# Two gate matrices summed by GpSimd, and all other sums moved inside the first attention

## The chip, the cores and the metric

One Trainium2 chip, 8 cores. Each core has TensorE (PE) for products, VectorE (DVE), ScalarE (ACT) and GpSimd (POOL) for the rest, and SyncE (SP), which issues the transfers here. All cores run the same program: two cores share a sample, each computes all keys and values of it and half of the rows of the output. The metric is the device time of the slowest core, in microseconds (us); lower is better.

## The reference, cut to what matters

Two layers. Before each layer a vector c is turned into six modulation vectors of 512: shift, scale and gate for the attention, and the same for the feed-forward part.

```python
mod = (_silu(L0_c) @ L0_wmod).reshape(4, 6, 1, -1)        # L0_wmod is 512 x 3072
sa, ca, ga, sb, cb, gb = (mod[:, i] for i in range(6))
ga = (2 * (ga >= 0) - 1) * jnp.maximum(jnp.abs(ga), 0.25)  # gb alike
h = _layernorm(x) * (1 + ca) + sa
x = x + ga * attention0(h, ...)                            # 8 heads, 512 x 512 scores each
h = _layernorm(x) * (1 + cb) + sb
x = x + gb * ffn0(h, ...)
# the second layer: the same with L1_c, L1_wmod, attention1 and ffn1
```

So there are 12 products of a vector with a 512 x 512 matrix. The kernel computes each as a sum over the rows of the matrix, weighted with silu(c).

## The kernel before

**Modulation.** A matrix comes as four chunks of 128 rows, 128 x 512 numbers each, 1 MB in all, into one of two slots of `wmod` (RING = 2). An engine forms `wsum` = sum over the four chunks of chunk times a column of `silu`: one `tensor_scalar` (L764) and three `scalar_tensor_tensor` (L767) on VectorE, four "parts" (`mod_part`, L753). `wsum` has two halves, used in turn. TensorE then adds up the 128 rows with a product: `modulation` (L982, four products with one column) for shifts and scales, `gate_sum` (L992, one product with `fours`) for gates. ScalarE copies the result out of PSUM; a gate is then bounded by GpSimd in four operations (`bounded_gate`, L417) and multiplied into the output weights (`gated`, L432).

The twelve matrices are numbered n = 0 to 11 in the order mod0.0, mod0.1, gate0.0, gate0.1, mod0.3, mod0.4, mod1.0, mod1.1, gate1.0, gate1.1, mod1.3, mod1.4. Three rules tie them:

- the transfer of matrix n waits until matrix n - 2 is summed (`load_mod`, L323, on SP's queue, where the transfers behind it wait too: those of the feed-forward weights behind n = 5, wk, wq, wv and wo of the second layer behind n = 8);
- the first part of matrix n waits until TensorE has done the product of matrix n - 2, `filled(dve, MOD_JOBS[n - 2])` at L763, since it overwrites that half of `wsum`;
- TensorE's product of matrix n waits for its sum (`s_msum`).

**The first attention.** 32 units (8 heads, 4 blocks of keys), counted u = 0 to 31 on TensorE, which works in the order of the code. A unit is one product of keys by queries (job e0.u, banks K0 and K1, L1089), ahead of it in time one or two products of queries by keys whose row maxima are needed (x0.n, n = 0 to 31, banks X0, X1 and X2 in turn, L1071), and the values products of the unit two back (four with 256 columns, L1103). `ahead0` (L131) says how far the x0 go: x0.16 and x0.17 are issued in unit 5, x0.18 in unit 6, x0.19 in unit 7, and then one each: x0.20 in unit 8, x0.24 in 12, x0.28 in 16, x0.31 in 19. ScalarE takes the exponential of e0.u (L605). VectorE takes the maxima of x0.n (`tensor_reduce`, L809), which frees the bank of x0.(n + 3), and behind each reduction from x0.12 on it does one part of a weight matrix. After x0.7, x0.15, x0.23 and x0.31 it splits the maxima (L749, L751), which TensorE turns (`mx0`, L1079, in units 3, 6, 14 and 22).

The table `BETWEEN0` (L66) says in which unit TensorE and ScalarE do a modulation job, at the unit's end:

```python
BETWEEN0 = [(3, "mx", 1), (6, "mx", 2), (7, "gate", 0, 0), (11, "gate", 0, 1), (14, "mx", 3), (15, "mod", 0, 3),
            (19, "mod", 0, 4), (22, "mx", 4), (23, "mod", 1, 0)]
```

VectorE's list of parts is made from the same table: 20 parts behind x0.12 to x0.31 (matrices n = 2 to 6), and 8 more behind the loop (mod1.1 and gate1.0, n = 7 and 8).

**Behind the attention.** TensorE ends the values (six with 256 columns into A, then 16 into K2). VectorE makes four small constants, then for each half of the tokens a reciprocal (L842) and a product into `oT0` (L844). TensorE multiplies `oT0` by wo0 (y0.0 to y0.3, L1176; y0.0 and y0.2 have the residual added by a product with `ident`, L1174), VectorE and GpSimd make the statistics of the normalisation (L706, L708, L409 to L415), ScalarE and VectorE the normalised tiles, and TensorE turns them (`turned`, L1026). Ahead of `turned(1)` stands mod1.1, behind it gate1.0 (L998), then the products with war (L1204).

## Time and profile before

| | |
|---|---|
| median of 3 runs | 261.19 us (258.95 to 261.34) |
| profiled execution, slowest core | 257.8 us (cores: 248.8 to 257.8) |
| TensorE busy | 229.4 us, 89% |
| VectorE busy | 171.4 us, 66% |
| GpSimd busy | 109.7 us, 43% |
| ScalarE busy | 94.9 us, 37% |
| moved by DMA | 22.97 MB, mean 89 GB/s |

The profiled execution is one of its own, with hardware records of every instruction; its span is that of the slowest core from its first to its last instruction. "Busy" of TensorE is modelled and is not work at full speed. The chip grants TensorE a clock that the profile shows as a fraction: 1.00 is 2.4 GHz, 0.50 is 1.2 GHz. In the rows below "start us, us" are start and duration, `x4` four instructions drawn together (the duration is then that of the whole stretch), and `[2.98 <-DVE oT L844]` the idle time of the engine before the row and what ended it.

### The profile page before, as it was taken

Reading aid. Unit: us, or ns where it says so; the run is one execution under the profiler, and the core shown is the slowest. Engines: PE = TensorE matmul, PEld = TensorE weight load, DVE = VectorE, ACT = ScalarE, POOL = GpSimd, SP = SyncE. Lnnn points to the kernel's source line nnn. Section 1 sums busy time; section 2 is a strip of 40 time slices with the busy share of each in tenths; the row PEclk is TensorE's granted clock in tenths of the full one; section 3 lists DMA queues with packets and bytes.
Section 4 is the critical chain, followed back from the end, with each engine's and each line's share of the span. In section 5 each row is a group of like instructions: output and inputs, shape, how many; then the busy total and the mean of one; then the engine's idle time right before and its main releaser. Section 6 shows DMA issues by size and latency. Waiting matters only on the chain. (4 is left out here: it accounts for less than half of the span.)

```text
span 257.8 us, 3161 instructions; the slowest of 8 cores (248.8 to 257.8 us)
## 1 busy us (share of the span) xinstructions
PE 229.4 (89%) x1092; PEld 167.8 (65%) x1092; DVE 171.4 (66%) x375; ACT 94.9 (37%) x166; POOL 109.7 (43%) x125
## 2 busy tenths in 40 slices
PE   0769988999989599988979849999989999999995
PEld 0756756878878349856648737576656565548782
DVE  5972578999694983597732786679675940495442
ACT  7322572544446023300334412556435466202010
POOL 8520000099999333591599999000820000002800
PEclk9985999999999965999999967999999999999999
DMA  5989300467619970002930000600000000000002
GB/s 112 285 201 322 146 0 1 150 199 252 204 23 298 281 294 2 0 4 45 369 74 0 3 0 0 203 4 0 0 0 3 0 1 0 3 0 0 4 0 81
DMA packets 15214, 22.97 MB, mean 89 GB/s; under 512 B 1949, under 2 KB 5021, under 8 KB 15198
## 3 DMA queue, kind: packets, MB, share of 16 engines
q1 hardware_dynamic: 15198, 22.77, 28.5%
q8 instruction: 9, 0.15, 0.2%
q14 instruction: 7, 0.06, 0.1%
HBM read 21.72 MB, written 0.52 MB: 86 GB/s over the span
## 5 line engine op out<-in xcount | busy, mean ns | idle before, releaser
L668 ACT ACTIVATE PR<-K 128x512 f32<-128x512 f32 (+2 forms) x48 | 24.8, 524 | 22.5 <-PE K L1311 22.2
L1329 PE MATMUL X<-PR,vals 128*128 128x512 f32 (+3 forms) x96 | 32.5, 442 | 0.1
L767 DVE SCALAR_TENSOR_TENSOR wsum<-wmod,silu,wsum 128x512 f32<-128x512 f32 x36 | 31.7, 881 | 1.0
L409 POOL TENSOR_TENSOR vareps<-mv,epscol 128x1 f32<-128x1 f32 x14 | 2.8, 202 | 65.3 <-DVE mv L708 65.3
L1309 PE MATMUL K<-QS,KS 128*128 128x512 f32 (+2 forms) x48 | 25.8, 545 | 0.0
L605 ACT ACTIVATE PR<-K 128x512 f32<-128x512 f32 x32 | 19.1, 597 | 13.9 <-PE K L1089 13.3
L423 POOL TENSOR_SCALAR gsign<-gate 128x512 bf16<-128x512 f32 x4 | 8.5, 2117 | 36.0 <-ACT gate L538 36.0
L809 DVE TENSOR_REDUCE mcol<-X 128x1 f32<-128x512 f32 x32 | 21.5, 684 | 2.0 <-PE X L1071 1.9
L1288 PE MATMUL X<-KS,QS 96*128 96x512 f32 (+1 forms) x64 | 20.6, 392 | 1.4 <-DVE mcol L930 0.8
L930 DVE CUSTOM_DVE_ANT_0 war<-X,maskq 128x384 f32<-128x384 f32 (+3 forms) x32 | 15.0, 488 | 7.9 <-PE X L1288 7.8
L912 DVE RECIPROCAL sums<-X 64x256 f32<-64x256 f32 x6 | 10.6, 1760 | 13.3 <-PE X L1329 13.0
L1089 PE MATMUL K<-QS,KS 128*128 128x512 f32 x32 | 17.9, 558 | 1.4 <-issue 0.7
L1103 PE MATMUL A<-PR,vals 128*128 128x256 f32 x64 | 18.8, 380 | 0.0
L930 DVE CUSTOM_DVE_ANT_0 wqk<-X,maskq 128x512 f32<-128x512 f32 (+3 forms) x32 | 15.0, 488 | 5.1 <-PE X L1288 5.0
L1103 PE MATMUL K<-PR,vals 128*128 128x256 f32 x64 | 17.9, 378 | 0.0
L1329 PEld LDWEIGHTS X<-PR,vals 128*128 128x128 f32 x96 | 15.6, 193 | 2.5 <-issue 1.0
L563 ACT ACTIVATE QS<-T 32x512 fp32r<-32x512 f32 (+1 forms) x17 | 10.0, 590 | 19.0 <-PE T L1298 11.0
L1014 PE MATMUL K<-ident 128*128 128x128 f32 x44 | 8.5, 362 | 7.6 <-DVE fours L780 7.6
L1288 PEld LDWEIGHTS X<-KS,QS 96*128 96x128 f32 x64 | 11.7, 206 | 3.6 <-DVE mcol L930 2.7
L1103 PEld LDWEIGHTS A<-PR,vals 128*128 128x128 f32 x64 | 12.1, 190 | 2.5 <-ACT PR L605 0.2
L559 ACT ACTIVATE PR<-x,shifts,rstd 128x512 f32<-128x512 f32 x10 | 8.1, 813 | 14.9 <-POOL shifts L415 14.9
L1103 PEld LDWEIGHTS K<-PR,vals 128*128 128x128 f32 x64 | 12.1, 189 | 1.7
(261 smaller groups left out, 538.4 us busy)
## 6 DMA issues: line engine op xcount, KB each, us to landing
wmod<-in_wmod SPq DMA_DIRECT2D x10, 1024.0 KB, 7.7
wmod<-in_wmod SPq DMA_DIRECT2D x8, 256.0 KB, 7.8
x<-in_x SPq DMA_DIRECT2D x4, 256.0 KB, 5.2
wbase<-in_wbase SPq DMA_DIRECT2D x1, 1024.0 KB, 12.8
wq<-in_wq SPq DMA_DIRECT2D x1, 1024.0 KB, 10.9
wo<-in_wo SPq DMA_DIRECT2D x1, 1024.0 KB, 14.9
wbase<-in_wW SPq DMA_DIRECT2D x1, 1024.0 KB, 7.7
wq<-in_wQK SPq DMA_DIRECT2D x1, 1024.0 KB, 5.5
```

Of the source, the lines that this page charges most:

```text
L563: act.activation(dst, src, ACT.Copy).then_inc(drain(job), 1)
L605: act.activation(PR[:, h % 2, kt * N:(kt + 1) * N], bank(f"e0.{u}")[:, :], ACT.Exp).then_inc(drain(f"e0.{u}"), 1)
L668: act.activation(PR[:, kh % 2, o:o + w], bank(f"e1.{u}")[:, 0:w], ACT.Exp, scale=HD1 ** -0.5)\
L767: dve.scalar_tensor_tensor(out=wsum[:, n % 2, :], in0=w, scalar=f, in1=wsum[:, n % 2, :], op0=ALU.mult, op1=ALU.add).then_inc(s_mstep if c ...
L809: dve.tensor_reduce(mcol[:, s % 2, k, qt:qt + 1], bank(job)[:, :], AX.X, ALU.max, negate=True)\
L912: dve.reciprocal(sums[:, own], bank(job)[HALF:P, own]).then_inc(drain(job), 1)
L930: dve.tensor_tensor_reduce(out=junk[n % 2][:, o:o + w], in0=bank(job)[:, o:o + w], in1=maskq[:, N - w:N], scale=-1.0, scalar=BIG, op0=ALU. ...
L1089: pe.matmul(bank(job)[:, :], KS[:, h, kt * P:(kt + 1) * P], QS0[:, h // 2, :], start=True, stop=True)\
L1103: mm = pe.matmul(bank(job)[:, 0:N // 2], vals[:, at:at + P], PR[:, h % 2, o:o + N // 2], start=(h == 0 and kt == 0), stop=(h == H0 - 1 and ...
L1288: mm = pe.matmul(bank(job)[:, o:o + w], QS[0:STACK, g, pr, tq, :], KS[0:STACK, 2 * g + k, 0:w], start=True, stop=True)
L1309: pe.matmul(dst, KS[:, kh, kt * P:(kt + 1) * P], QS[:, g, pr:pr + n_pr, kt:TT, :], start=True, stop=False)
L1329: mm = pe.matmul(bank(job)[:, kt * P:N], vals[:, at:at + P], PR[:, kh % 2, o:o + 2 * KW[kt]], start=(j == 0 and kt == 0), stop=(j == HEADS ...
```

## The change

GpSimd forms the sums of gate0.0 and gate0.1 (n = 2 and 3, `BY_POOL`) as soon as their transfers have landed, ahead of `bounded_gate(0, 0)`: per matrix four products of a chunk with a column of `silu` broadcast over 512 (the first into `wsum`, three in place into `wmod`), then three additions into `wsum`. `summed` lets TensorE and SP wait for the right engine's sum. VectorE's list of parts loses these 8, and the remaining 20 of the first two layers' list (n = 4 to 8) take the 20 places behind x0.12 to x0.31. The 8 parts behind the loop are gone. TensorE and ScalarE do the jobs earlier, and mod1.1 and gate1.0 move from `turned(1)` into the attention. gate1.0 overwrites `gate[:, 0]`, so ScalarE waits for `wo0` being gated, as before.

```diff
-BETWEEN0 = [(3, "mx", 1), (6, "mx", 2), (7, "gate", 0, 0), (11, "gate", 0, 1), (14, "mx", 3), (15, "mod", 0, 3),
-            (19, "mod", 0, 4), (22, "mx", 4), (23, "mod", 1, 0)]
+BETWEEN0 = [(2, "gate", 0, 0), (3, "mx", 1), (6, "mx", 2), (7, "gate", 0, 1), (10, "mod", 0, 3), (14, "mx", 3), (15, "mod", 0, 4),
+            (19, "mod", 1, 0), (22, "mx", 4), (23, "mod", 1, 1), (27, "gate", 1, 0)]
+BY_POOL = (2, 3)
...
+        def summed(eng, n):
+
+            if n in BY_POOL:
+                eng.wait_ge(s_psum, BY_POOL.index(n) + 1)
+            else:
+                eng.wait_ge(s_msum, n + 1 - sum(m < n for m in BY_POOL))
...
-                sp.wait_ge(s_msum, n - RING + 1)
+                summed(sp, n - RING)
...
+            def mod_product(n):
+
+                f = silu[:, n // 6 * CH:n // 6 * CH + CH]
+                i = BY_POOL.index(n)
+                gp.wait_ge(ld_mod[n % RING], 16 * (n // RING))
+                filled(gp, MOD_JOBS[n - 2])
+                for c in range(CH):
+                    w = wmod[:, n % RING, c, :]
+                    gp.tensor_tensor(w if c else wsum[:, n % 2, :], w, f[:, c:c + 1].to_broadcast([P, D]), ALU.mult).then_inc(s_pstep, 1)
+                for c in range(1, CH):
+                    gp.wait_ge(s_pstep, i * (2 * CH - 2) + CH + c - 1)
+                    gp.tensor_tensor(wsum[:, n % 2, :], wsum[:, n % 2, :], wmod[:, n % RING, c, :], ALU.add)                        .then_inc(s_pstep if c < CH - 1 else s_psum, 1)
...
+            gp.wait_ge(s_silu, 3)
+            for n in BY_POOL:
+                mod_product(n)
             bounded_gate(0, 0)
...
             normalised(1, x)
-            modulation(1, 1)
             for c in (0, 2):
                 modulated(1, c)
-            gate_sum(1, 0)
...
-            parts += [(1, kind, c) for kind in (1, 2) for c in range(CH)]
+                     for _, what, layer, kind in [job for job in BETWEEN0 if job[1] != "mx"][len(BY_POOL):] for c in range(CH)]
...
-            for part in parts:
-                mod_part(*part)
-
...
-            modulation(1, 1)
             turned(1)
-            gate_sum(1, 0)
```

Where the sums and products stand:

| matrix | first part behind, before | after | needs the product of | which stands in unit, before | after |
|---|---|---|---|---|---|
| gate0.0 (n = 2) | x0.12 | GpSimd | mod0.0 | ahead of the loop | ahead of the loop |
| gate0.1 (3) | x0.16 | GpSimd | mod0.1 | ahead of the loop | ahead of the loop |
| mod0.3 (4) | x0.20 | x0.12 | gate0.0 | 7 | 2 |
| mod0.4 (5) | x0.24 | x0.16 | gate0.1 | 11 | 7 |
| mod1.0 (6) | x0.28 | x0.20 | mod0.3 | 15 | 10 |
| mod1.1 (7) | behind the loop | x0.24 | mod0.4 | 19 | 15 |
| gate1.0 (8) | behind the loop | x0.28 | mod1.0 | 23 | 19 |

TensorE in units 7 and 8, after: x0.19 (bank X1), the values products, gate0.1's product (L1018), then unit 8 with x0.20, which needs bank X2 read, that is the reduction of x0.17.

```order
L1109 MATMUL K1<-QS,KS 128x512 [waits read_K1]
L1091 MATMUL X1<-KS,QS 128x512 [waits read_X1]
L1123 MATMUL A<-PR,vals 128x256 [waits read_K1]
L1123 MATMUL K2<-PR,vals 128x256
L1018 MATMUL T<-wsum,fours 128x512 [waits read_T,pool_mod_summed]
L1109 MATMUL K0<-QS,KS 128x512 [waits read_K0,read_T]
L1091 MATMUL X2<-KS,QS 128x512 [waits read_X2,read_K1,read_K0]
L1123 MATMUL A<-PR,vals 128x256 [waits read_K0]
```

Before, gate0.1's product (L998) stood in unit 11, behind x0.23 and ahead of x0.24 (bank X0):

```order
L1089 MATMUL K1<-QS,KS 128x512 [waits read_K1]
L1071 MATMUL X2<-KS,QS 128x512 [waits read_X2]
L1103 MATMUL A<-PR,vals 128x256 [waits read_K1]
L1103 MATMUL K2<-PR,vals 128x256
L998 MATMUL T<-wsum,fours 128x512 [waits read_T,mod_summed]
L1089 MATMUL K0<-QS,KS 128x512 [waits read_K0]
L1071 MATMUL X0<-KS,QS 128x512 [waits read_X0,read_K1,read_K0]
```

The product moved four units ahead, and waits for GpSimd's sum in place of VectorE's.

VectorE at x0.15 to x0.18, after. Its rows inside the loop are the same as before, only the matrices differ: the `TENSOR_SCALAR` behind x0.16 (bank X1) now begins mod0.4 and waits, in `full_T`, for gate0.1's product; behind it stands the reduction of x0.17 (X2).

```order
L791 SCALAR_TENSOR_TENSOR wsum<-wmod,silu,wsum 128x512 [waits mod_step]
L832 TENSOR_REDUCE mcol<-X1 128x1 [waits full_X1]
L788 TENSOR_SCALAR wsum<-wmod,silu 128x512 [waits full_T,ld_mod1]
L832 TENSOR_REDUCE mcol<-X2 128x1 [waits full_X2]
L791 SCALAR_TENSOR_TENSOR wsum<-wmod,silu,wsum 128x512 [waits mod_step]
```

VectorE at the end of the loop, before, from the split of the last maxima to the first reciprocal:

```order
L749 CAST mpad<-mcol 128x4x2 [waits read_X1,full_T,read_X0,read_X2]
L751 TENSOR_TENSOR mpad<-mcol,mpad 128x4x2 [waits max_high]
L767 SCALAR_TENSOR_TENSOR wsum<-wmod,silu,wsum 128x512 [waits mod_step]
L764 TENSOR_SCALAR wsum<-wmod,silu 128x512 [waits full_T,ld_mod1]
L767 SCALAR_TENSOR_TENSOR wsum<-wmod,silu,wsum 128x512 [waits mod_step] x3
L764 TENSOR_SCALAR wsum<-wmod,silu 128x512 [waits full_T,ld_mod0]
L767 SCALAR_TENSOR_TENSOR wsum<-wmod,silu,wsum 128x512 [waits mod_step] x3
L831 CAST identb<-ident 128x128 [waits ld_consts]
```

And after:

```order
L773 CAST mpad<-mcol 128x4x2 [waits read_X1,full_T,read_X0,read_X2]
L775 TENSOR_TENSOR mpad<-mcol,mpad 128x4x2 [waits max_high]
L791 SCALAR_TENSOR_TENSOR wsum<-wmod,silu,wsum 128x512 [waits mod_step]
L851 CAST identb<-ident 128x128 [waits ld_consts]
L852 CAST maskk<-maskk_f 128x128
L854 CAST emapf<-emap 128x15 [waits ld_ffn0]
```

The eight parts behind the last one of the loop are gone.

## Rows read from the trace of the kernel before

**Rows 1.** The cores view: span and mean granted TensorE clock.
```profile
core 1: 257.8 us, clock 0.954
core 7: 253.3 us, clock 0.966
```
**Rows 2.** Timeline of VectorE, core 1, behind the attention: start, duration, operation.
```profile
83.02 4.10 DVE L767 SCALAR_TENSOR_TENSOR wsum<-wmod,silu,wsum 128x512 f32<-128x512 f32 x3
...
88.25 1.76 DVE L842 RECIPROCAL sums<-A 64x256 f32<-64x256 f32 x1
...
92.63 0.68 DVE L706 BATCH_NORM_STATS2 st<-X 128x6 f32<-128x512 f32 x1
```
**Rows 3.** Timeline of TensorE, core 1, the same stretch.
```profile
83.06 3.62 PE L1103 MATMUL K<-PR,vals 128*128 128x256 f32 x16
...
90.52 1.98 PE L1176 MATMUL X<-wo,oT 65*128 65x512 f32 x4 [2.98 <-DVE oT L844]
...
104.10 1.02 PE L998 MATMUL T<-wsum,fours 128*128 128x512 f32 x2
```
**Rows 4.** Windows: busy by engine, clock, DMA share; core 1, then core 4.
```profile
92.00:98.00 6.00, 6.00 (x14) 2.92 (x12) 4.47 (x11) 2.86 (x5) 3.03 (x9) 0.56 0.55 207
...
75.00:87.00 12.00, 10.24 (x34) 8.78 (x34) 11.13 (x11) 3.35 (x7) 9.35 (x7) 0.57 0.47 131
```
**Rows 5.** Timelines of core 7: normalisation's first row, gate1.0's product behind the turning.
```profile
91.76 0.68 DVE L706 BATCH_NORM_STATS2 st<-X 128x6 f32<-128x512 f32 x1
...
98.75 1.02 PE L998 MATMUL T<-wsum,fours 128*128 128x512 f32 x2
```
**Rows 6.** Timeline of TensorE, core 1, in the loop.
```profile
49.31 1.02 PE L998 MATMUL T<-wsum,fours 128*128 128x512 f32 x2
...
51.31 0.58 PE L1089 MATMUL K<-QS,KS 128*128 128x512 f32 x1
...
52.64 0.58 PE L1089 MATMUL K<-QS,KS 128*128 128x512 f32 x1
...
75.05 0.95 PE L989 MATMUL T<-ones,wsum 128*128 128x1 f32 x8
```
**Rows 7.** Timeline of VectorE, core 1, while GpSimd has nothing to do.
```profile
47.78 0.68 DVE L809 TENSOR_REDUCE mcol<-X 128x1 f32<-128x512 f32 x1
48.38 0.74 DVE L767 SCALAR_TENSOR_TENSOR wsum<-wmod,silu,wsum 128x512 f32<-128x512 f32 x1
49.04 0.68 DVE L809 TENSOR_REDUCE mcol<-X 128x1 f32<-128x512 f32 x1
```
**Rows 8.** Timeline of VectorE, core 1, while GpSimd works.
```profile
57.41 1.66 DVE L767 SCALAR_TENSOR_TENSOR wsum<-wmod,silu,wsum 128x512 f32<-128x512 f32 x1
...
67.16 0.49 DVE L764 TENSOR_SCALAR wsum<-wmod,silu 128x512 f32<-128x512 f32 x1 [1.98 <-DMA wmod<-in_wmod]
...
68.16 1.16 DVE L767 SCALAR_TENSOR_TENSOR wsum<-wmod,silu,wsum 128x512 f32<-128x512 f32 x1
69.25 0.68 DVE L809 TENSOR_REDUCE mcol<-X 128x1 f32<-128x512 f32 x1
```
**Rows 9.** Timeline of GpSimd, core 1: four products each.
```profile
67.25 6.13 POOL L434 TENSOR_TENSOR wbase<-wbase,gate 128x512 f32<-128x512 f32 x4
...
141.30 5.03 POOL L434 TENSOR_TENSOR wo<-wo,gate 128x512 f32<-128x512 f32 x4
```
**Rows 10.** DMA issues: us to landing (15.0, 59.1), then two of SP's timeline.
```profile
wmod<-in_wmod SPq DMA_DIRECT2D x1, 1024.0 KB, 9.6
...
wmod<-in_wmod SPq DMA_DIRECT2D x1, 1024.0 KB, 8.0
...
52.08 0.51 SPq L350 DMA_DIRECT2D war<-in_war  x1
...
56.62 0.78 SPq L357 DMA_DIRECT2D maskk_f<-in_maskk  x1
```
**Rows 11.** Timeline of TensorE, core 1: turning of the last maxima.
```profile
73.46 0.66 PE L1079 MATMUL T<-ident,mpad 128*128 128x128 f32 x4 [0.79 <-DVE mpad L751]
```

More of the change, by code:

```diff
@@ L95, in job_table @@
     add("pv0.0", "A", 2), add("pv0.1", "K2", 2)
-    add("mod1.1", "T"), add("gate1.0", "T")
     for q, bank in enumerate(("X1", "X2", "K0", "K1")):
@@ L256, in build @@
         s_mstep, s_msum = sem("mod_step"), sem("mod_summed")
+        s_pstep, s_psum = sem("pool_mod_step"), sem("pool_mod_summed")
         s_init = sem("init")
@@ L535, in gate_sum @@
                 filled(act, job)
-                if layer:
-                    act.wait_ge((s_wog, s_bg)[which], 1)
+                if layer and which:
+                    act.wait_ge(s_bg, 1)
+                elif layer:
+                    act.wait_ge(s_wog, 1)
                 act.activation(gate[:, which, :], bank(job)[:, :], ACT.Copy).then_inc(drain(job), 1)
@@ L765, in mod_part @@
                 else:
-                    dve.wait_ge(s_mstep, n * (CH - 1) + c)
+                    dve.wait_ge(s_mstep, (n - sum(m < n for m in BY_POOL)) * (CH - 1) + c)
                     dve.scalar_tensor_tensor(out=wsum[:, n % 2, :], in0=w, scalar=f, in1=wsum[:, n % 2, :], op0=ALU.mult,
@@ L802, in _ @@
             parts = [(layer, GATES[kind] if what == "gate" else kind, c)
-                     for _, what, layer, kind in [job for job in BETWEEN0 if job[1] != "mx"] for c in range(CH)]
-            parts += [(1, kind, c) for kind in (1, 2) for c in range(CH)]
+                     for _, what, layer, kind in [job for job in BETWEEN0 if job[1] != "mx"][len(BY_POOL):] for c in range(CH)]
             for n in range(UNITS0):
@@ L985, in modulation @@
                 n = MOD_JOBS.index(job)
-                pe.wait_ge(s_msum, n + 1)
+                summed(pe, n)
                 free(pe, job)
@@ L995, in gate_sum @@
                 n = MOD_JOBS.index(job)
-                pe.wait_ge(s_msum, n + 1)
+                summed(pe, n)
                 free(pe, job)
```

## The prediction

> **What bounds the kernel now.** The cores view comes first: core 1 is the slowest of eight, 257.8 us, core 7 takes 253.3 [rows 1]. Then the timelines of core 1 over the end of the first attention. VectorE has sums of weight matrices left when the attention is over; the last three multiply-adds run to 87.1, then come the small copies and, at 88.25, the first reciprocal; the normalisation starts at 92.63 [rows 2]. TensorE ends its last values product at 86.7 (83.06 + 3.62) and waits 2.98 for the divided output [rows 3]. So at this place VectorE sets the end, 3.6 us behind what TensorE allows. Behind the wait the granted clock is 0.56 on core 1 over 92 to 98, so mostly at 1.2 GHz [rows 4], and from the start of the normalisation to the end of the turning (where the gate product L998 stands) 11.5 us pass (92.63 to 104.10), on core 7, which idles less, 7.0 (91.76 to 98.75) [rows 2, 3, 5]. What follows is a chain with TensorE and the normalisations; core 7 needs 154.5 from L998 to its end (253.3 - 98.75).
>
> Inside the attention TensorE is the bound, and VectorE just keeps up: a unit of TensorE (one K, one X, two A, two K products) takes 1.33 (51.31 to 52.64) [rows 6]; VectorE's share per unit, one reduction and one multiply-add, 0.60 + 0.66 = 1.26 while GpSimd is quiet (47.78 to 49.04) [rows 7], but 0.60 + 1.09 = 1.69 while GpSimd multiplies wbase (68.16 to 69.25) [rows 8].
>
> **The change, part by part.**
>
> *Removed behind the loop.* Eight parts on VectorE, which ended at 87.1 [rows 2]. The reciprocal could then start once pv0.0 is filled, and the second, which counts, 0.15 after TensorE's last product, at E. From there to the normalisation: the second reciprocal and product 2.15 (half of 88.25 to 92.63 is 2.19) [rows 2], so it starts at E + 2.3. The two products of TensorE that stood in the turning (mod1.1, gate1.0) lay beside the normalisation and beside VectorE's scaling of hT; I take 0, at most 0.9 gained.
>
> *GpSimd's 14 instructions.* No such product with a broadcast column is in the trace. Nearest rows: 1.26 each (5.03 / 4) and 1.53 (6.13 / 4) [rows 9]. The first matrix is issued at 15.0 and lands 9.6 later, at 24.6 [rows 10]. Seven instructions end at 33.4 to 35.3, fourteen at 42.2 to 46.0. Gate0.0's product stands in unit 2, near 40, gate0.1's in unit 7, near 50 [rows 6]: both are in time, cost 0. GpSimd's later work starts at about 43 to 46 in place of 51, so it is busy beside the loop to its end.
>
> *Moved into the loop.* Two more TensorE jobs: 0.9 for a gate product (1.02 less the overlap) and 0.9 for a modulation (0.95) [rows 6].
>
> *The wait that this adds.* VectorE's part list is the same 20 entries behind x0.12 to x0.31, but each matrix stands one place earlier, and its first part waits until TensorE has read the half of wsum two sums back. Before, those products stood in units 7, 11 and 15, ahead of the units (8, 12, 16) that issue x0.20, x0.24, x0.28: no wait. Now the sum behind x0.16 (unit 5) waits for unit 7, that behind x0.20 (unit 8) for unit 10, x0.24 (12) for 15, x0.28 (16) for 19. Behind the waiting part stand the reductions that free the three X banks, and TensorE waits for these. I follow it on core 1:
>
> - The first wait ends with gate0.1: 49.31 + 1.02, plus 0.9 for the new product in unit 2, is 51.2 [rows 6]. TensorE's unit 8 needs x0.17 read: the first part 0.40 (0.49 less the overlap [rows 8]), the reduction 0.7, so 1.15 later with the signal; the rest of the unit 1.1, two units 2.66, mod0.3 0.9: 57.0.
> - Second wait, 57.0: TensorE has a unit in hand. Five units 6.65, the turned maxima 0.5, mod0.4 0.9: 65.1. With VectorE at 1.69 a unit, x0.24 is read at 57.0 + 0.4 + 3 x 1.69 + 0.6 + 0.7 = 63.8, and mod0.4 ends 2.0 later: 65.8.
> - Third, 65.1 to 65.8: 1.15 + 1.1 + 3 x 1.33 + 0.9 = 7.15, or at VectorE's contended pace 0.4 + 3 x 1.69 + 0.7 + 2.0 = 8.2. So 72.2 to 74.0.
> - Fourth: the group up to the last maxima. Quiet it is 0.4 + 0.6 + 0.66 + 0.6 + 0.66 + 0.7 + 0.55 = 4.2; the same group before took 6.3 (67.16 to 73.46) [rows 8, 11]. The maxima are turned at 76.4 to 80.3, before at 73.46.
> - From there to E 13.2 before (73.46 to 86.7) [rows 3, 11], now 0.9 more for gate1.0: E is 90.5 to 94.4, the normalisation starts at 92.8 to 96.7, L998's place (+7.0 at 2.4 GHz [rows 5]) at 99.8 to 103.7.
>
> Between the ends I take the multiply-adds as contended for two thirds, as GpSimd gates and splits wbase from about 60 to 75: E = 93.2, L998's place 102.5. With core 7's 154.5 behind it the span is 257.0, without contention 254.3, with all of it 258.2.
>
> *The contention.* One multiply-add of 0.74 took 1.16 beside GpSimd's products and one 1.66 [rows 7, 8]: so up to 0.92 more, not always. The Trainium skill, SBUF — State Buffer, on the two sides of SBUF, says that GpSimd and a VectorE instruction with two SBUF inputs lock a port pair against each other for the whole instruction, and that the loser blocks; the trace agrees with a delay in kind, with 0.42 as its usual size.
>
> *The clock.* TensorE's waits in the loop grow from 0.8 at the maxima [rows 11] to 1.15 in unit 8, 1.15 in unit 16 and, before the last maxima, 4.2 to 6.3 less three units of at most 1.33, so 0.2 to 2.3, and more with short units. The wait at 87 to 90 vanishes: the first half of the output is ready, and the second is ready at E + 2.3 while y0.0 and y0.1 are multiplied. On core 1 the clock fell behind a wait of 2.98 [rows 3, 4]; core 4 shows 0.57 in 75 to 87, inside the attention [rows 4]. One such fall costs 4.5 (11.5 less 7.0) [rows 2, 3, 5]. Eight cores have to go through without one; I take one fall on the slowest core.
>
> **Sum.** 257.0 + 4.5 = 261.5 against 257.8: +3.7. The runs' median is 261.19, 3.4 above the profiled span (their lowest is 258.95); the difference is put on it: 264.9.
>
> **The rivals.**
>
> - *The clock holds everywhere.* For it: single waits are shorter than 2.98, and the idle stretch behind the attention is gone. Against: they are more, and core 4 fell inside the loop. 257.0, so -0.8: 260.4, no measurable change. 0.30.
> - *VectorE keeps its quiet pace and the clock holds.* The place is the loop from unit 11 on, the price 2.7 of span; 254.3, so -3.5: 257.7, faster. It decides if E is under 91.5. For it: VectorE no longer waits 1.98 for a matrix [rows 8], and its tail is gone. Against: GpSimd works through the whole loop. 0.13.
> - *The lock is full each time* (1.66, pitch 0.6 + 1.58): 0.49 more in about eight units, +4 on 258.2, and the fall 4.5: 266.7, so 270.1. Against: most rows show 1.16. The page on SBUF named above would have it so. 0.05.
> - *A load comes late.* The load of mod1.0's matrix goes out behind that of mod0.4's, which waits for GpSimd's fourteenth instruction, and behind seven small ones (52.08 to 57.4: 5.3) [rows 10]. At 46.0 + 0.4 + 5.3 + 8.0 it lands at 59.7, at 1.26 an instruction at 55.9; it is wanted at 57.0. Up to 2.3 more: 263.8, so 267.2. 0.07.
> - The change does nothing: not possible, the order differs.
>
> **How the numbers follow.** The forecast (one fall of the clock) has 0.45; its own range is 262.5 to 267. Within 1% of 261.19 (258.6 to 263.8) is about what a measurement of this kernel can tell from no change. Slower over 1%: 0.45 + 0.05 + 0.07 less a part of the forecast that stays under 263.8, 0.53. Faster over 1%: 0.13. The same: 0.34. The range reaches down to the lower part of the second rival and up past the late load: 258.3 to 269.
>
> **What would show it.** Right: VectorE's first part of each sum waits for a TensorE product behind x0.16, x0.20, x0.24, x0.28; X products wait for VectorE's reductions in units 8 and 16; the last values product ends near 93 on core 1 and no wait for oT0 follows; TensorE's clock is near 0.5 for some 8 us on the slowest core; GpSimd's 14 instructions at 1.26 to 1.53. Wrong: E under 91.5, multiply-adds mostly at 0.74, a clock of 1.00 from 62 to 104 on all cores, or a later stage that moves by itself.

## The result, and the profile after the change

| | before | after |
|---|---|---|
| median of six runs each | 261.26 us (258.95 to 273.55) | 273.09 us (266.20 to 281.16) |
| ratio | 1 | 1.0301 (95%: 1.0245 to 1.0357) |
| VectorE busy | 171.4 us | 164.1 us |
| GpSimd busy | 109.7 us | 122.0 us |

The change makes the kernel 3.0% slower. The median after is higher still because in three of its six runs some cores ran at a lower clock to the end (0.81 over 180 to 205 us on core 0), as other kernels do at times; the other three took 266.20 to 266.63, and the ratios of this document leave such runs out. The times listed give less than this ratio, 1.022 (266.48, the mean of the three, against 260.63, the mean of the four before under 262). The repeat on another chip has 266.49 against 258.50, so 8.0 us, and 1.031.

What follows reads core 7 of the profiled execution, which kept its clock to the end, and a second profile of the same kernel ("changed, again" in the table of experiments). The cores view of the profiled execution:

```profile
core 3: 261.0 us, clock 0.967
core 7: 259.9 us, clock 0.967
```

And of the second profile, its slowest core and core 7:

```profile
core 5: 266.5 us, clock 0.936
core 7: 259.9 us, clock 0.967
```

Core 7 took 253.3 before [rows 1]. The timeline of GpSimd on core 7 after (start, duration, operation):

```profile
24.81 1.04 POOL L448 TENSOR_TENSOR wsum<-wmod,silu 128x512 f32<-128x512 f32 x1 [9.71 <-DMA wmod<-in_wmod]
25.81 3.04 POOL L448 TENSOR_TENSOR wmod<-wmod,silu 128x512 f32<-128x512 f32 x3
28.92 3.99 POOL L451 TENSOR_TENSOR wsum<-wsum,wmod 128x512 f32<-128x512 f32 x3
32.86 1.04 POOL L448 TENSOR_TENSOR wsum<-wmod,silu 128x512 f32<-128x512 f32 x1
33.86 3.04 POOL L448 TENSOR_TENSOR wmod<-wmod,silu 128x512 f32<-128x512 f32 x3
36.98 3.98 POOL L451 TENSOR_TENSOR wsum<-wsum,wmod 128x512 f32<-128x512 f32 x3
```

Products take 1.01, additions 1.33; both sums are ready at 40.96, earlier than forecast. The maxima are split and turned five times: behind x0.3 too, with the turning ahead of unit 0, besides the four named for the kernel before. VectorE, core 7: the first two splits of the maxima (`CAST`, `TENSOR_TENSOR`), a part in the attention, the four first parts with their waits, and the end:

```profile
32.38 0.56 DVE L773 CAST mpad<-mcol 128x4 fp32r<-128x4 f32 x1
32.98 0.96 DVE L775 TENSOR_TENSOR mpad<-mcol,mpad 128x4 fp32r<-128x4 f32 x1
...
37.60 0.68 DVE L773 CAST mpad<-mcol 128x4 fp32r<-128x4 f32 x1 [0.20 <-DVE mcol L832]
...
50.23 1.78 DVE L791 SCALAR_TENSOR_TENSOR wsum<-wmod,silu,wsum 128x512 f32<-128x512 f32 x1
...
55.00 0.49 DVE L788 TENSOR_SCALAR wsum<-wmod,silu 128x512 f32<-128x512 f32 x1 [2.39 <-PE T L1018]
...
61.12 1.35 DVE L788 TENSOR_SCALAR wsum<-wmod,silu 128x512 f32<-128x512 f32 x1 [0.93 <-PE T L1009]
...
71.81 0.74 DVE L788 TENSOR_SCALAR wsum<-wmod,silu 128x512 f32<-128x512 f32 x1 [2.31 <-PE T L1009]
...
81.18 0.49 DVE L788 TENSOR_SCALAR wsum<-wmod,silu 128x512 f32<-128x512 f32 x1 [3.01 <-PE T L1009]
...
99.65 1.76 DVE L862 RECIPROCAL sums<-K 64x256 f32<-64x256 f32 x1 [1.18 <-PE K L1123]
...
101.79 0.68 DVE L730 BATCH_NORM_STATS2 st<-X 128x6 f32<-128x512 f32 x1
```

The row at 101.79 answers to 91.76 in [rows 5]. Each split instruction takes 0.17 on every core before; on core 7:

```profile
33.85 0.17 DVE L749 CAST mpad<-mcol 128x4 fp32r<-128x4 f32 x1
```

TensorE, core 7, after: the first two turnings, the waits for VectorE, and the end of the values:

```profile
33.99 0.66 PE L1099 MATMUL T<-ident,mpad 128*128 128x128 f32 x4 [1.11 <-DVE mpad L775]
...
41.43 1.91 PE L1018 MATMUL T<-wsum,fours 128*128 128x512 f32 x2
...
44.77 0.60 PE L1099 MATMUL T<-ident,mpad 128*128 128x128 f32 x4
...
52.67 0.50 PE L1091 MATMUL X<-KS,QS 96*128 96x512 f32 x1 [1.22 <-DVE mcol L832]
...
56.23 0.47 PE L1091 MATMUL X<-KS,QS 96*128 96x512 f32 x1 [1.11 <-DVE mcol L832]
...
73.30 0.47 PE L1091 MATMUL X<-KS,QS 96*128 96x512 f32 x1 [1.26 <-DVE mcol L832]
...
85.42 0.66 PE L1099 MATMUL T<-ident,mpad 128*128 128x128 f32 x4 [0.96 <-DVE mpad L775]
...
96.00 3.62 PE L1123 MATMUL K<-PR,vals 128*128 128x256 f32 x16
```

The first two turnings before, core 7:

```profile
34.28 0.66 PE L1079 MATMUL T<-ident,mpad 128*128 128x128 f32 x4
...
41.68 0.60 PE L1079 MATMUL T<-ident,mpad 128*128 128x128 f32 x4
```

And the windows of core 7, after (as [rows 4]): the clock falls early and in the third quarter of the attention, not behind it.

```profile
36.00:42.00 6.00, 5.37 (x13) 3.30 (x12) 4.53 (x8) 1.67 (x3) 4.72 (x4) 0.54 0.37 144
...
72.00:78.00 6.00, 4.74 (x15) 3.82 (x15) 6.00 (x8) 1.31 (x4) 6.00 (x5) 0.72 0.94 241
...
96.00:102.00 6.00, 6.00 (x23) 4.18 (x22) 4.49 (x5) 0.00 (x0) 0.00 (x0) 1.00 0.00 0
```

### The profile page after: what moved, and what is told of

The parts are those of the page before. It is cut to its first block and busy times, and to the rows that moved or that the text cites. A ratio compares the mean times of both kernels' runs of the same rounds, so it can differ in the third digit from the quotient of the medians.

```text
span 278.7 us, 3167 instructions; the slowest of 8 cores (259.9 to 278.7 us)
## 1 busy us (share of the span) xinstructions
PE 252.6 (91%) x1092; PEld 181.2 (65%) x1092; DVE 164.1 (59%) x367; ACT 94.8 (34%) x166; POOL 122.0 (44%) x139
## 5 line engine op out<-in xcount | busy, mean ns | idle before, releaser
L1347 PE MATMUL X<-PR,vals 128*128 128x512 f32 (+3 forms) x96 | 38.6, 513 | 0.1
L692 ACT ACTIVATE PR<-K 128x512 f32<-128x512 f32 (+2 forms) x48 | 24.8, 524 | 28.2 <-PE K L1329 28.0
L1327 PE MATMUL K<-QS,KS 128*128 128x512 f32 (+2 forms) x48 | 28.9, 610 | 0.0
L791 DVE SCALAR_TENSOR_TENSOR wsum<-wmod,silu,wsum 128x512 f32<-128x512 f32 x30 | 26.1, 869 | 0.8
L1306 PE MATMUL X<-KS,QS 96*128 96x512 f32 (+1 forms) x64 | 21.7, 415 | 0.3 <-issue 0.2
L1109 PE MATMUL K<-QS,KS 128*128 128x512 f32 x32 | 19.4, 606 | 1.4 <-issue 0.7
L1347 PEld LDWEIGHTS X<-PR,vals 128*128 128x128 f32 x96 | 18.4, 224 | 3.0 <-issue 1.9
L1123 PE MATMUL K<-PR,vals 128*128 128x256 f32 x64 | 19.1, 400 | 0.0
L1091 PE MATMUL X<-KS,QS 96*128 96x512 f32 x32 | 14.1, 469 | 4.9 <-DVE mcol L832 4.8
L1306 PEld LDWEIGHTS X<-KS,QS 96*128 96x128 f32 x64 | 12.9, 227 | 2.3 <-DVE mcol L950 1.1
L1327 PEld LDWEIGHTS K<-QS,KS 128*128 128x128 f32 x48 | 10.7, 223 | 4.5 <-issue 3.8
## 6 DMA issues: line engine op xcount, KB each, us to landing
wbase<-in_wbase SPq DMA_DIRECT2D x1, 1024.0 KB, 12.5
```

The lines of the kernel that those rows point to most:

```text
L692: act.activation(PR[:, kh % 2, o:o + w], bank(f"e1.{u}")[:, 0:w], ACT.Exp, scale=HD1 ** -0.5)\
L791: dve.scalar_tensor_tensor(out=wsum[:, n % 2, :], in0=w, scalar=f, in1=wsum[:, n % 2, :], op0=ALU.mult, op1=ALU.add).then_inc(s_mstep if c ...
L1091: pe.matmul(bank(job)[:, :], QS0[0:STACK, h // 2, qt * P:(qt + 1) * P], KS[0:STACK, h, :], start=True, stop=True).then_inc(fill(job), 1)
L1109: pe.matmul(bank(job)[:, :], KS[:, h, kt * P:(kt + 1) * P], QS0[:, h // 2, :], start=True, stop=True)\
L1123: mm = pe.matmul(bank(job)[:, 0:N // 2], vals[:, at:at + P], PR[:, h % 2, o:o + N // 2], start=(h == 0 and kt == 0), stop=(h == H0 - 1 and ...
L1306: mm = pe.matmul(bank(job)[:, o:o + w], QS[0:STACK, g, pr, tq, :], KS[0:STACK, 2 * g + k, 0:w], start=True, stop=True)
```

## The experiments

Theories. **W**: the added wait of each first part makes the loss. **C**: GpSimd's added work slows VectorE beside it. **J**: the two more TensorE jobs inside the attention. **S**, formed on the way: what C costs lies in the first two splits and in what follows them.

Three marks are read from the timelines of all eight cores: E, the end of the last values product (median core); N, the first row of the normalisation behind the attention (median core); R, the reciprocal of the router (L869 before), on the slowest core. The ratio is to the kernel before in the same comparison. The expectations' absolute times were made from 261 us for the kernel before, which took 258.8 to 259.7 there (medians), so ratios decide. Diffs are shortened to the lines that matter; `...` marks a cut.

| kernel | median us | ratio (95%) | E | N | R slowest |
|---|---|---|---|---|---|
| before | | 1 | 87.0 | 91.8 | 111.6 |
| changed | 273.09 | 1.0301 (1.0245 to 1.0357) | 99.9 | 102.1 | 117.3 |
| four places for a sum | 260.50 | 1.0039 (1.0003 to 1.0075) | 92.4 | 94.6 | 113.0 |
| one column of 512 | 262.40 | 1.0148 (1.0101 to 1.0195) | 96.3 | 98.4 | 114.5 |
| products back | 264.60 | 1.0251 (1.0170 to 1.0331) | 98.3 | 100.4 | 116.3 |
| before + spare work | 263.07 | 1.0166 (1.0105 to 1.0227) | 89.3 | 94.8 | 115.7 |
| the same, tiles set later | 263.91 | 1.0080 (1.0028 to 1.0131) | 96.2 | 98.3 | 116.2 |
| parts from x0.16 | 256.92 | 0.9860 (0.9783 to 0.9936) | 89.8 | 92.0 | 111.5 |
| that, one column | 253.22 | 0.9739 (0.9666 to 0.9813) | 86.9 | 89.1 | 104.6 |
| that, in halves | 256.20 | 0.9845 (0.9780 to 0.9910) | 89.0 | 91.2 | 107.2 |
| that, held | 254.73 | 0.9858 (0.9796 to 0.9920) | 88.6 | 90.8 | 105.8 |
| changed, gating later | 266.96 | 1.0351 (1.0264 to 1.0438) | 99.3 | 101.4 | 117.8 |
| changed, held | 264.95 | 1.0227 (1.0138 to 1.0315) | 97.7 | 99.9 | 117.5 |
| changed, again | 266.30 | 1.0309 (1.0229 to 1.0389) | 100.8 | 103.0 | 120.2 |
| parts from x0.16, again | 256.03 | 0.9866 (0.9823 to 0.9909) | 89.8 | 92.0 | 108.3 |
| held, again | 253.99 | 0.9798 (0.9751 to 0.9846) | 87.7 | 89.8 | 106.6 |
| one column, again | 252.73 | 0.9742 (0.9704 to 0.9780) | 86.4 | 88.6 | 105.5 |

**Four places for a sum**, so that no first part waits for a product only two sums back:

```diff
+SLOT = [0, 1, 2, 3, 0, 1, 2, 3, 0, 1, 0, 1]      # 2 and 3 are the halves of xq
...
-                    if n >= 2:
-                        filled(dve, MOD_JOBS[n - 2])
+                    if LAST[n] is not None:           # the last sum in the same place
+                        filled(dve, MOD_JOBS[LAST[n]])
```

> The changed kernel with four places for a sum in place of two (the idle tile xq lends two), so that a first part waits for the product four sums back, which is long done. In the changed kernel on core 7 the four first parts waited 2.39, 0.93, 2.31 and 3.01 us for TensorE, 8.6 in all. Theory W (the added wait makes the loss): those waits are gone, TensorE's waits for reductions in units 7 to 17 (5.1 on core 7) shrink to under 2, the last values product ends near 94 on core 7 in place of 99.5, and the time comes back to 261 (259.5 to 262.5). Theory C (VectorE is slowed beside GpSimd, and the wait only shows it): VectorE's pace is the bound with or without the wait, the end of the values moves by under 2 us, 264.5 to 266. Theory J (the two more TensorE jobs inside the attention): they stay, so at most half comes back, 263.5 to 265.

W held: ratio 1.0039, so 2.6 of the 3.0% came back, and E is 7.5 earlier. The timeline of VectorE, core 4, around x0.16:

```profile
48.85 1.77 DVE L797 SCALAR_TENSOR_TENSOR wsum<-wmod,silu,wsum 128x512 f32<-128x512 f32 x1
...
51.14 0.47 DVE L794 TENSOR_SCALAR wsum<-wmod,silu 128x512 f32<-128x512 f32 x1
```

And that of TensorE, in unit 7:

```profile
51.27 0.50 PE L1097 MATMUL X<-KS,QS 96*128 96x512 f32 x1 [1.24 <-DVE mcol L838]
```

The first part starts at once (0.60 after the reduction ahead of it, which ran from 50.54). From the fourth turning of maxima to the fifth core 7 needs 12.5 (65.9 to 78.4), the changed kernel 17.1 (68.3 to 85.4). But TensorE's wait of 1.2 in unit 7 stays: it has another cause.

**One column.** GpSimd's 14 instructions work on one column of 512:

```diff
-gp.tensor_tensor(w if c else wsum[:, n % 2, :], w, f[:, c:c + 1].to_broadcast([P, D]), ALU.mult)
+gp.tensor_tensor(w[:, 0:1] if c else wsum[:, n % 2, 0:1], w[:, 0:1], f[:, c:c + 1], ALU.mult)
...                                                # the additions alike
```

> The changed kernel with GpSimd's 14 instructions cut to one of their 512 columns; the two gates then are computed from numbers that are not their sums (this part of the computation is left out). Every wait and the order stay. Theory C (contention): VectorE's small split of the maxima near 33 and 37 (0.56 and 0.96 us on core 7) takes 0.2 again, TensorE's clock stays at 1.00 there, and the parts of mod0.3 and mod0.4 at 49 to 53 run at 0.74: 261 to 263. Theory W: the first parts still wait 0.9 to 3 us at x0.16 to x0.28, and only what lies ahead of 55 us gets shorter: 264 to 266. Theory J: no change, 266.

Half of the loss went: 1.0148. By the ratio that is W's band (264 to 266 over 261 is 1.011 to 1.019; the median as such, 262.40, would be in C's), by the trace both C and W are real: no core's clock falls in the attention before 68 us and no TensorE wait for the first split is left, as C had it, and the waits in the attention stand as they were, as W had it. C's third sign failed: parts of mod0.3 still took up to 1.77. VectorE, core 4, behind x0.16:

```profile
54.13 0.49 DVE L788 TENSOR_SCALAR wsum<-wmod,silu 128x512 f32<-128x512 f32 x1 [2.39 <-PE T L1018]
```

TensorE, core 4, unit 7:

```profile
51.80 0.50 PE L1091 MATMUL X<-KS,QS 96*128 96x512 f32 x1 [1.24 <-DVE mcol L832]
```

The first two turnings, core 7:

```profile
34.45 0.66 PE L1099 MATMUL T<-ident,mpad 128*128 128x128 f32 x4
...
42.71 0.60 PE L1099 MATMUL T<-ident,mpad 128*128 128x128 f32 x4
```

The wait in unit 7 is there as well, so it isn't made by the 14 instructions. I took it to be made by GpSimd's next work, the bounding of gate0.0, which starts at 44.07 on core 7 in place of 51 or so, once its product stands in unit 2.

**Products back.** The jobs of mod1.1 and gate1.0 around the second turning again:

```diff
-            (19, "mod", 1, 0), (22, "mx", 4), (23, "mod", 1, 1), (27, "gate", 1, 0)]
+            (19, "mod", 1, 0), (22, "mx", 4)]
...
+            modulation(1, 1)
             turned(1)
+            gate_sum(1, 0)
```

> The changed kernel with the jobs of mod1.1 and gate1.0 on TensorE and ScalarE put back around the second turning; VectorE's and GpSimd's sums stay where the change put them. Theory J (the two more jobs inside the attention cost): the last values product ends 1.9 us earlier and nothing is lost behind it, 263 to 264.5, and more if a clock fall goes with it. Theory W: all four waits lie ahead of both jobs, the jobs move 1.9 us from ahead of the last values product to the turning, where one lies in a wait of TensorE: 264.5 to 266.5.

1.0251: the two jobs are a small term, about 0.5%, inside the intervals. Neither theory's time fits (over 261 they are 1.008 to 1.013 and 1.013 to 1.021), since both started from too low a time for the changed kernel; W is the nearer. E moved by 1.6 where 1.9 was expected.

**Spare work in the kernel before**, on tiles that nothing reads:

```diff
+            gp.memset(xq[:, :, :], 1.0).then_inc(s_spare, 1)      # at the start of the program
+            gp.memset(oT1[:, :, :], 1.0).then_inc(s_spare, 1)
...
+                for c in range(CH):                          # twice, for two matrices
+                    gp.tensor_tensor(spare[c], spare[c], silu[:, c:c + 1].to_broadcast([P, D]), ALU.mult)
+                for c in range(1, CH):
+                    gp.tensor_tensor(spare[0], spare[0], spare[c], ALU.add)
...
```

> The kernel before the change with 14 GpSimd instructions of the same shape, on tiles that nothing reads, at the place where the change puts its own, all within GpSimd's wait for gate0.0's product. Theory C (contention by the added work): the early split is slowed, TensorE's clock falls at 37 to 43, 263 to 266 against 261. Theory W: no wait is added, 261 to 262.5. Theory J: no change, 261.

1.0166, but not a clean number: the two fillings of 0.95 each stand ahead of the first normalisation, and on core 1 TensorE's first product starts at 9.67 in place of 7.63. So it was tried again with the fillings moved behind that, to 15 us.

> The kernel before the change with the 14 instructions on spare tiles once more, with the two tiles set just ahead of them and not at the program's start, where the setting delayed everything by 1 to 2 us. Theory C (14 GpSimd instructions beside VectorE's short splits and their sequel cost time by themselves): 1.007 to 1.013. Rival: it was the late start, 0.998 to 1.004.

1.0080, in the band of C, and again not clean: the fillings now met a `TENSOR_SCALAR` of VectorE that takes 0.49 before. VectorE, core 7:

```profile
14.88 2.27 DVE L778 TENSOR_SCALAR wsum<-wmod,silu 128x512 f32<-128x512 f32 x1
```

GpSimd, core 7:

```profile
15.03 0.95 POOL L453 MEMSET xq<- 128x1024 f32 x1
...
15.92 0.95 POOL L454 MEMSET oT<- 128x1024 f32 x1
```

It waited through both and cost 1.8 by itself, as much as the ratio shows (0.8% of 259 is 2.1). E moved much further than the time, 96.2 against 87.0 before: in this run mod1.0's matrix also came 1.9 to 6.1 late, and TensorE waited for the last maxima up to 4.7. These two runs can't price the contention; the pairs with one column do.

**Parts from x0.16.** VectorE's list starts four units of x0 later, still with two halves of `wsum`; its last four parts stand behind x0.31.

```diff
-                if n >= 12:
+                if n >= 16:
                     mod_part(*parts.pop(0))
+            for part in parts:
+                mod_part(*part)
```

> The changed kernel, with VectorE's list of parts begun behind x0.16 in place of x0.12 (its last four parts then stand behind x0.31), and still two halves of wsum. Each first part again stands behind a product that is already done: x0.20 needs gate0.1's of unit 7, x0.24 mod0.3's of unit 10, x0.28 mod0.4's of unit 15. Theory W (the loss in the loop is the parts standing one place too early for two halves): the same gain as with four places, so a ratio to the kernel before of 1.000 to 1.008, the last maxima 12.5 us behind those ahead of them (the changed kernel: 17.1), no first part waits over 0.3 us for TensorE. Rival L (the four parts left behind the loop cost what the change took away): they are done at about 80, ahead of the last values product at 88 to 92, so under W they cost nothing; under L the first reciprocal waits, and the ratio is 1.012 or more.

0.9860, better than W asked for (1.000 to 1.008) and faster than the kernel before; L (1.012 or more) fell. From the fourth turning to the fifth it takes 12.2 on seven cores (W: 12.5). No first part waits for TensorE, the four parts behind the loop lie under the values (in the repeat below, core 7's VectorE is idle for 3.92 ahead of the first reciprocal), and the wait in unit 7 is gone too: no parts stand behind x0.12 to x0.15, where GpSimd bounds gate0.0. VectorE, core 4, the first part, contended, and with no wait ahead:

```profile
47.49 1.27 DVE L788 TENSOR_SCALAR wsum<-wmod,silu 128x512 f32<-128x512 f32 x1
```

TensorE, core 4, x0.19 in unit 7:

```profile
49.64 0.39 PE L1093 MATMUL X<-KS,QS 96*128 96x512 f32 x1
```

> The same with GpSimd's 14 instructions cut to one of 512 columns (the two gates are then not computed: this part of the computation is left out). It is the bound for a version without either cost. If the two costs are separate and add, 1.5% less than with the whole instructions: a ratio of 0.985 to 0.993 to the kernel before. If GpSimd's instructions cost only by way of the added wait, the same as with them, 1.000 to 1.006.

0.9739, below the band that I gave, since the kernel under it was faster than I had expected; the difference of the two is 1.2%, near the 1.5% for separate costs. So GpSimd's instructions cost by themselves, with no added wait in the program.

**In halves.** Each of the 14 instructions in two of 256 columns, on top of the parts from x0.16:

```diff
+                    for h in range(2):
+                        part = slice(h * D2, (h + 1) * D2)
+                        gp.tensor_tensor(w if c else wsum[:, n % 2, part], w, f[:, c:c + 1].to_broadcast([P, D2]), ALU.mult)
...                                                # the additions alike
```

> The kernel with the parts from x0.16 on, and each of GpSimd's 14 instructions cut into two of 256 columns. If VectorE's short split waits for the GpSimd instruction that runs, the longest split instruction falls from 0.96 to 1.18 us to 0.5 to 0.7, TensorE's wait for the split maxima falls from 1.0 to 1.5 to under 0.8, its clock falls on fewer cores, and the ratio is 0.994 to 1.001. If VectorE waits until GpSimd's queue pauses, the split's times stay and so does the ratio, 1.000 to 1.008.

0.9845, below both bands, which were made from a slower kernel under it, and not to be told from 0.9860. The clock fell early on three cores, where it had fallen on five. On seven cores TensorE waited 0.42 to 0.76 for the first split, as forecast for a wait of one instruction. Core 6 shows the rival: VectorE's `CAST` of 128 x 4 numbers took 2.80 (0.17 before), beside six products in a row, and ended with them (35.35 against 31.84 + 3.48 = 35.32); it cost TensorE 2.56. VectorE, core 6:

```profile
32.55 2.80 DVE L779 CAST mpad<-mcol 128x4 fp32r<-128x4 f32 x1
```

GpSimd, core 6:

```profile
31.84 3.48 POOL L451 TENSOR_TENSOR wmod<-wmod,silu 128x256 f32<-128x256 f32 x6
```

**Held.** GpSimd's second sum stands aside for the two splits:

```diff
+                if i:
+                    gp.wait_ge(s_mlo, 1)      # first split done
...
+                if i:
+                    gp.wait_ge(s_mlo, 2)      # second split done
```

> The kernel with the parts from x0.16 on, and GpSimd's second sum made to stand aside from VectorE's first two splits of the maxima: its products wait until the first split is done (about 1.4 us later than now), its additions until the second. In the kernel with the parts from x0.16 on, both instructions of a split ended together with the GpSimd instruction then running (core 5: 33.10 and 34.09 against 33.03 and 34.04). Theory S (what is left of the cost of GpSimd's sums lies in these two splits and the clock falls behind them): no TensorE wait over 0.3 us for the first split maxima, no clock under 0.97 at 36 to 48, ratio 0.973 to 0.980, as with one column. Rival: it lies elsewhere (gate products, VectorE's drains), the ratio stays at 0.984 to 0.988.

The trace is what S asked for: no wait for the first split over 0.1, no clock under 0.97 from 36 to 48 on any core. The ratio is the rival's (0.984 to 0.988): 0.9858 beside 0.9860. Core 6 at the first split:

```profile
34.38 0.32 DVE L777 CAST mpad<-mcol 128x4 fp32r<-128x4 f32 x1
34.74 0.17 DVE L779 TENSOR_TENSOR mpad<-mcol,mpad 128x4 fp32r<-128x4 f32 x1
```

The two ratios come from different comparisons with intervals of 1.2 and 1.5%. So three kernels were set beside each other again:

> The kernel with the parts from x0.16 on, beside the two below on one chip. Theory S (the splits are the whole of the contention's cost): median 2 to 3 us above the held one, as its profiled spans were 257.7 against 252.1. Rival: no difference over 1 us.

> The held one. Theory S: within 1 us of the one with one column, since both show no wait for the first split, no clock fall at 36 to 48 and spans of 252.1 and 251.3. Rival: 2 us or more above it, then something besides the splits is slowed.

> One column of 512 in GpSimd's 14 instructions (the two gates are not computed), as the lower bound: 252.5 to 254 us.

256.03, 253.99 and 252.73: the holds give 2.0 us of the 3.3 that the 14 instructions cost, as S had it for the first; the held one is 1.3 above the bound, a little more than the 1 us that S allowed. So in this comparison most of the contention's cost lies in the two splits, not all; the first one had shown nothing, and the two intervals overlap, so the size stays rough. Of the 1.3, the traces of core 0 show 0.4 between the first two turnings (33.13 to 41.78 held, 33.16 to 41.41 with one column) and 0.5 between the last two: the second split's `CAST` still took 0.56 on every core.

**Holds on the changed kernel**, and **gating later** (`bounded_gate(0, 0)` held until VectorE has summed mod0.3: `gp.wait_ge(s_msum, 3)`):

> The changed kernel with the same two holds of GpSimd's second sum around the first two splits, everything else as changed. Theory S: what one column in place of 512 gave, 1.014 to 1.018. If the holds don't help, 1.027 to 1.033; if the later second sum (about 1 us) makes mod0.4's matrix late, a wait for a transfer shows at x0.16 and the ratio is above 1.03.

> The changed kernel with GpSimd's bounding of gate0.0 and gating of wo0 held until VectorE has summed mod0.3 (behind x0.15). In the changed kernel this GpSimd work came forward from about 51 to 44 and lies beside the parts of mod0.3; the part behind x0.15 took 1.77 to 1.78, and TensorE waited 1.2 for x0.19's bank in unit 7, which the prediction had not. Theory G: that wait is gone (under 0.3), gate0.1's product stands 1.8 behind the third maxima in place of 3.3, and the ratio falls by 0.4 to 0.7%, from 1.030 to 1.023 to 1.026. Rival: VectorE's pace of one part a unit is too slow even alone: the wait stays at 0.8 or more, 1.028 to 1.032.

Held: 1.0227, 0.7% down where 1.5% was expected. The waits for the splits went, but the second sum is later, so the load behind it is, and with it mod1.0's on the same queue. VectorE, core 1, behind x0.20:

```profile
59.36 1.07 DVE L792 TENSOR_SCALAR wsum<-wmod,silu 128x512 f32<-128x512 f32 x1 [3.76 <-DMA wmod<-in_wmod]
```

TensorE, core 1, waiting for it in turn:

```profile
61.18 0.77 PE L1095 MATMUL X<-KS,QS 96*128 96x512 f32 x1 [3.08 <-DVE mcol L836]
```

I had looked for the late transfer at x0.16; it came at x0.20. On the eight cores it is 0.9 for a product on one and 1.5 to 5.0 for the transfer on the others. With the parts from x0.16 on the same holds show it on one of 16 cores, and 0.60 long.

Gating later: the wait in unit 7 is gone on every core (gate0.1's product stands 1.8 behind the third maxima in place of 3.3, 52.2 against 50.5 on core 1), so theory G named its cause. The time did not follow: 1.0351, misses for both bands. The gating is now beside the later groups; on core 1 TensorE waits 2.41 for the last maxima, and VectorE's first parts still wait 0.63 to 2.99 for products. From the third turning to the fourth core 1 took 14.9 in place of 17.7, from the fourth to the fifth 19.3 in place of 17.1: the gain was given back there.

The changed kernel again gave 1.0309 in place of 1.0301:

> The changed kernel once more, beside the others on the same chip: 1.0245 to 1.0357, as in its first comparison.

## Why the prediction missed

The direction was right, slower, and so was the wait that the change adds. Off were the size and the place of most of the loss. The median of 273.09 is above the range of 258.3 to 269. The three runs of 266.2 to 266.6 lie in it, near the 264.9 of the forecast, but that is luck: the forecast had 1.4% for the change where 3.0% was measured, and its sum holds two large errors of opposite sign, an attention that ends 6.4 later than worked out and a fall of the clock, +4.5, that didn't come. The step that failed first is the one that put GpSimd's 14 instructions at "cost 0". On core 7, against the forecast's steps (made for core 1, whose E in the second profile is 100.1):

| step | forecast | core 7 after |
|---|---|---|
| gate0.1's product done | 51.2 | 55.0 |
| mod0.3's | 57.0 | 61.1 |
| mod0.4's | 65.1 to 65.8 | 71.8 |
| mod1.0's | 72.2 to 74.0 | 81.2 |
| last maxima turned | 76.4 to 80.3 | 85.4 |
| E | 93.2 (90.5 to 94.4) | 99.6 |
| normalisation | E + 2.3 | 101.8, E + 2.2 |
| clock fall behind it | +4.5 | none |
| end | 257.0, with the fall 261.5 | 259.9 |

- **The added waits: right in kind and place.** All four first parts wait for exactly the products named, and the X products of units 8 and 16 waited 1.11 and 1.26 where 1.15 was worked out. The experiment with four places shows them to be worth 2.6%.
- **"The first wait ends with gate0.1: ... 51.2": failed, 3.8 early.** Two things were missing. First, "both are in time, cost 0" for GpSimd's 14 instructions looked only at when their results are wanted, and "contention" was priced for the multiply-adds of the attention alone. The instructions lie from 24.8 to 40.96, and the first two splits with them: TensorE waited 1.11 and then 0.63, its clock fell to 0.50 to 0.67 from 36 to 44, gate0.0's product took 1.91 in place of 1.02. From one turning to the next core 7 took 10.8 (33.99 to 44.77); before it took 7.4, to which the product should have added 0.9. That is 2.5 lost. With the instructions cut to one column core 7 needs 8.3 (34.45 to 42.71), and all of it is gone. The loss goes with the clock and not with the wait as such: cores 3 and 6 of the changed kernel kept 1.00 there and took 8.3 and 8.5, core 6 behind a wait of 1.43; the six cores whose clock fell took 10.5 to 11.6. Second, "GpSimd's later work starts at about 43 to 46 in place of 51" was noted, and then no VectorE part beside it was made longer: behind x0.15 one took 1.78 where 0.74 is quiet, and unit 7 waited 1.22 for it. That is 1.5 (gate0.1's product 3.3 behind the third maxima in place of 1.8). The first turning was 0.3 earlier than before, which makes up the difference to 3.8.
- **The third and fourth group: undersized,** 10.7 and 9.4 where 8.1 to 8.8 and 7.1 to 8.2 were worked out. The contended first part was taken at 0.40 and took 1.35 (61.12); in 72 to 78 the clock was 0.72, and it fell there on seven of eight cores (in the second profile on four, between 72 and 80). The last group, 4.2, was at its quiet bound: GpSimd had ended at 79.95 (78.68 + 1.27). By the two thirds that the forecast took between its bounds, that is 2.1 and 1.6 more and 1.4 less, 2.3 together; with 3.8 from the first step and 0.3 from the second it is the 6.4 by which E was late.
- **"I take one fall on the slowest core" (+4.5): failed.** In both profiles of the changed kernel, on all 16 cores, the way from the normalisation to the router's reciprocal is 14.2 to 14.5, as on the cores without a fall before; three cores before needed 15.7 to 19.0. VectorE was idle when E came, so TensorE multiplied on. The falls lie inside the first attention, at 36 to 48 and at 72 to 80, where waits of about 1 us come several in a row; which of them brings a fall isn't shown.
- **"With core 7's 154.5 behind it": too long for core 7.** From the router's reciprocal to the end it took 147.1 before and 143.9 in the changed kernel (143.8 in the second profile), so of the 6.4 only 2.9 arrive at the end. The median of eight cores went from 145.8 to 144.9 in the second profile. Why it is shorter is not shown.
- **The late load,** given 0.07, is not in the changed kernel, as GpSimd's instructions were shorter than assumed. It appeared where the second sum was held and VectorE asked for mod1.0's matrix at 55.6 (59.36 less 3.76) in place of 60.2 (61.12 less 0.93). Its "up to 2.3 more" is 2.7 by its own numbers (59.7 less 57.0).
- **"The lock is full each time", given 0.05, "0.49 more in about eight units".** The full wait is real but in another place: it hit a part here and there (1.78), and above all the splits of 128 x 4 numbers. On core 7 both instructions of the first split end with the GpSimd instruction that they met: 32.38 + 0.56 = 32.94 against 28.92 + 3.99 = 32.91, and 32.98 + 0.96 = 33.94 against 32.86 + 1.04 = 33.90. The Trainium skill, SBUF — State Buffer, on the two sides of SBUF, says that a GpSimd instruction that reads SBUF and one of VectorE with two SBUF inputs exclude each other for a whole instruction, and that the loser blocks. The rows of the `TENSOR_TENSOR` agree, as far as the ends go; 2.27 and 2.80 are longer than any one GpSimd instruction beside them, so there VectorE seems to have lost again where GpSimd had the next one ready.

What the change bought shows in the kernel with parts from x0.16, which keeps four of the eight parts behind the loop: they are hidden completely, so taking out the last four was worth nothing. The rest was worth something. N comes 2.2 behind E in place of 4.8, and no core falls behind it. And mod1.0's matrix, which came 0.2 to 5.4 late before, came in time on all cores; before, TensorE waited 1.9 to 4.3 for the last maxima on three cores, and their clock fell inside the attention. Core 4 before:

```profile
70.69 0.49 DVE L764 TENSOR_SCALAR wsum<-wmod,silu 128x512 f32<-128x512 f32 x1 [5.40 <-DMA wmod<-in_wmod]
```

No run takes these gains apart. The changed kernel has them too; its parts list was pulled forward four more places, and that was most of the loss.

## What to carry to other kernels

Before moving a list of sums forward, write beside each one the product that must have read its buffer, and the unit in which that product stands; a lead of a single place turns a hidden wait into a lockstep of two engines. Price GpSimd work not by its own deadline but by every VectorE instruction that runs beside it, the tiny ones on TensorE's path first, and let GpSimd stand aside for them with a semaphore. Here the changed kernel with one number altered (12 to 16), and the loop over the parts that are left put back, is 1.3 to 1.4% faster than the one before, and with the two holds 1.4% in one comparison and 2.0% in the other (0.9858 and 0.9798), which is 4 to 5% below the change as it was made.

## What the runs showed of the hardware

- VectorE's instructions of 128 x 4 numbers, 0.17 alone, took up to 1.04 beside GpSimd's products of 1.01 (core 4 of the kernel with four places) and up to 1.22 beside its additions of 1.33 (core 6 there), and once 2.80 beside six half-sized products with no wait between them. A `MEMSET` does it too: 0.49 became 2.27 through two of them. Cutting GpSimd's instructions shorter gave 0.9845 beside 0.9860; a pause gave 0.9858 beside 0.9860, and 0.9798 beside 0.9866 in the repeat.
- Reductions of 128 x 512 from PSUM kept 0.67 to 0.69 through all of it.
- GpSimd's product with a broadcast column took 1.01 for 128 x 512, its addition of two full tiles 1.33.
- TensorE's granted clock fell to 0.50 (1.2 GHz) at 38 to 42 on core 7 of the changed kernel, behind waits of 1.11 and 0.63, and stayed at 1.00 on core 3 of the kernel with parts from x0.16, behind 1.09 and 0.91. What decides it is open.
